# Two more chunks of a depthwise convolution by row pairs, merged operations, and a new order of layer 0

## The diff under test

1. FP = (3, 4) beside FE = (4, 5): the early chunks stay what they were, but chunks (0,3) and (1,4) too go through layer 1 by row pairs. In layer 0 their z is left as one fp32 array where their x was, with no low part (no `k`); layer 1 then splits 25 chunks (23 before) and has 7 plain ones (9 before).
2. PLAN0 is a new string.
3. In layer 1 the pairs' operations work on flat rows: one VectorE operation where there were two, for the low part and for the way out of PSUM (even and odd columns at once), and output in two contiguous halves for each tile. A plain chunk's output leaves PSUM by ScalarE alone.
4. The number of splits after each step is a list, and the places of the differences are new.

```diff
+FP = (3, 4)
+FE_MIN, FP_MIN = min(FE), min(FP)
-STEPS0 = [(ch, -1) for ch in range(CPG)] + [(ch, q) for ch in range(CPG) for q in range(FE[ch])]
+STEPS0 = [(ch, -1) for ch in range(CPG)] + [(ch, q) for ch in range(CPG) for q in (*range(FP[ch]), *reversed(range(FP[ch], FE[ch])))]
+PLAIN0 = [k for k, (ch, q) in enumerate(STEPS0) if q < FP[ch]]
...
-STEPS1 = ([(ch, q) for pair in ((0, 1), (2,), (3,), (4,)) for ch in range(CPG) for q in pair if q < FE[ch]]
-          + [(ch, q) for q in range(FE_MIN, NQ) for ch in range(CPG) if q >= FE[ch]])
-SPLITS = STEPS1[NP0:]
+STEPS1 = ([(0, 0), (0, 1), (1, 0), (1, 1), (0, 2), (1, 2), (1, 3)]
+          + [(ch, q) for q in range(FP_MIN, NQ) for ch in range(CPG) if q >= FP[ch]])
+NP1 = sum(FP)
+SPLITS = STEPS1[NP1:]
...
-SPLIT_SLOT0 = 0
+SPLITS_IN = [2, 2, 1, 2, 2, 2, 2] + [1] * 2 + [2] * 5
...
-    return range(min(NE, max(0, 2 * (s - SPLIT_SLOT0))), min(NE, max(0, 2 * (s - SPLIT_SLOT0) + 2)))
+    return range(sum(SPLITS_IN[:s]), sum(SPLITS_IN[:s + 1]))
...
 PLAN0 = """
-    hhwlAlhxhcrlrumysvophlpiYflopkhfpfpiBkpdigolzfphpgklfgpZolghfigiggphpkofpkgfpopfffgfflkopfpfiggkgp
-    ifopfggigppgkpgiggoffkfofgfkoippfggigk
+    hhwlxluhvprrAlhmsoicoBylzfikhpkpghlppopfipfpflhklgfopdgpYgZhpfkiolggfiffpfkgfhopfpgpgflpopigfpfiko
+    gfggppppfikggggfigogfpfkgofiffkggoig
     """.replace(" ", "").replace("\n", "")
...
-                    A.activation(parts(ch, q)[0][:, :, PAD:], ps0(k), ACT.Identity, scale=scale,
-                                 accum_out=slot(0)).then_inc(s_zhi, 1)
+                    if k in PLAIN0:
+                        A.activation(parts(ch, q)[0][:, :, PAD:], ps0(k), ACT.Identity, scale=scale,
+                                     accum_out=slot(0)).then_inc(s_zhi, 1)
+                    else:
+                        A.activation(raw_of(ch, q), ps0(k), ACT.Identity, scale=ZR[ch],
+                                     accum_out=form_sums[:, ch, q + 1:q + 2]).then_inc(s_zhi, 1)
...
-                    _, even, odd = ps1_pairs(n)
-                    out = paired_out(s)[:, t0:t1]
-                    link(V.scalar_tensor_tensor(out[:, :, 1], odd, KS1[ch], out[:, :, 0], ALU.mult, ALU.add))
-                    V.scalar_tensor_tensor(out[:, :, 0], even, KS1[ch], out[:, :, 0], ALU.mult, ALU.add).then_inc(s_out_v, 1)
+                    out, words = part_out(n), (t1 - t0) * nc_of(q) // 2
+                    V.scalar_tensor_tensor(out, ps1_both(n), KS1[ch], out[:, 1:2].broadcast_to([P, 2, words]),
+                                           ALU.mult, ALU.add).then_inc(s_out_v, 1)
...
-                    af, e = af_of(*SPLITS[k]), e_of(*SPLITS[k])
-                    for r, v in enumerate((evens(raw_of(*SPLITS[k])), odds(raw_of(*SPLITS[k])))):
-                        V.scalar_tensor_tensor(af[:, 1, :, r], v, SZ, af[:, 0, :, r], ALU.mult, ALU.subtract)
+                    af, e = af_flat(*SPLITS[k]), e_of(*SPLITS[k])
+                    V.scalar_tensor_tensor(af[:, 1], raw_flat(*SPLITS[k]), SZ, af[:, 0], ALU.mult, ALU.subtract)
...
-                        pe.wait_ge(s_zlo, b[1] + 1)
+                        if b[1] in PLAIN0:
+                            pe.wait_ge(s_zlo, PLAIN0.index(b[1]) + 1)
+                        else:
+                            pe.wait_ge(s_junk, SUMS_DONE["i", b[1]])
...
 def out_split(s):
-    return TPC // 2 if banks(STEPS1[s][1]) > 1 else TPC
+    return TPC
```

More of the change, by code:

```diff
@@ L45 @@
 FE = (4, 5)
-FE_MIN = min(FE)
+FP = (3, 4)
+FE_MIN, FP_MIN = min(FE), min(FP)
 EARLY_LOADS = [(ch, q) for q in reversed(range(FE_MIN, NQ)) for ch in range(CPG) if q >= FE[ch]]
@@ L186 @@
 AHEAD = 2
-SPLIT_SLOT0 = 0
+SPLITS_IN = [2, 2, 1, 2, 2, 2, 2] + [1] * 2 + [2] * 5
+assert sum(SPLITS_IN) == len(SPLITS)
 def splits_after(s):
-    return range(min(NE, max(0, 2 * (s - SPLIT_SLOT0))), min(NE, max(0, 2 * (s - SPLIT_SLOT0) + 2)))
+    return range(sum(SPLITS_IN[:s]), sum(SPLITS_IN[:s + 1]))
 def tiles_of(s):
     ch, q = STEPS1[s]
-    n = TPC if q < FE[ch] or TPC * nc_of(q) // 2 <= BANK else TPC // 2
+    n = TPC if q < FP[ch] or TPC * nc_of(q) // 2 <= BANK else TPC // 2
     return [(t, t + n) for t in range(0, TPC, n)]
@@ L211, in parts_upto @@
     return sum(p[0] <= s for p in PARTS1)
[L214 to L217, removed]
+E_HOMES = {"spare": [(0, 3), (1, 4), (0, 12), (0, 14)], "bn": [(0, 4)], "big0": [(0, 5), (1, 5), (0, 6)],
+           "big1": [(1, 6), (0, 7), (1, 7), (0, 13)], "store0": [(0, 8), (1, 8), (0, 9), (1, 9), (1, 14)],
+           "store1": [(0, 10), (1, 10), (0, 11), (1, 11), (1, 12), (1, 13), (0, 15), (1, 15)]}
+E_SPACE = {"spare": BIG_WORDS, "bn": 6 * NBN, "big0": BIG_WORDS, "big1": BIG_WORDS, "store0": CHUNK_AT[1], "store1": CHUNK_AT[1]}
+E_FREE_AFTER = {"big0": (0, 1), "big1": (1, 1), "store0": (0, 2), "store1": (1, 2)}
 E_AT = {}
@@ L230, in before_in_channel @@
     ch, q = SPLITS[k]
-    return SPLITS.index((ch, q - 1)) if q > FE[ch] else None
+    return SPLITS.index((ch, q - 1)) if q > FP[ch] else None
 def e_free_after(ch, q):
     home = E_AT[ch, q][0]
-    return STEPS1.index((ch, 1 if home[1] == "big" else 2)) if home in ((ch, "big"), (ch, "store")) else None
+    return STEPS1.index(E_FREE_AFTER[home]) if home in E_FREE_AFTER else None
 def prep_for(step):
@@ L266, in unit_banks @@
         ch, q = STEPS1[PARTS1[u[1]][0]]
-        return banks(q) if q < FE[ch] else 3
+        return banks(q) if q < FP[ch] else 3
     return 1
@@ L397, in conv_kernel @@
         SB, SZ, INV_SN, INV_S2N = col(), col(), col(), col()
-        B0S, KW0S, ZS_ALL, ZSM_ALL, B1_ALL, KW1S, B1S_ALL, PS_UNITS, PS_OFF, BIAS0S, BSQS, G1S, MZCS, RMZS, KS1S, OBS = [col(CPG) for _ in range(16)]
+        B0S, KW0S, ZS_ALL, ZSM_ALL, B1_ALL, KW1S, B1S_ALL, PS_UNITS, PS_OFF, BIAS0S, BSQS, G1S, MZCS, RMZS, KS1S, OBS, ZR_ALL = [col(CPG) for _ in range(17)]
+        ZR = [ZR_ALL[:, ch:ch + 1] for ch in range(CPG)]
         ZS, ZSM, KW0, KW1, BSQ, G1, MZC, RMZ, KS1, OB = [[v[:, ch:ch + 1] for ch in range(CPG)] for v in (
@@ L431, in af_of, with af_flat, raw_flat @@
             v = store[ch][:, CHUNK_AT[q - 1]:CHUNK_AT[q - 1] + TPC * nc_of(q)]
-            return v.bitcast(F16).rearrange("p (h t two k) -> p h t two k", h=2, t=TPC, two=2)
+            return v.bitcast(F16).rearrange("p (h t k two) -> p h t two k", h=2, t=TPC, two=2)
+        def af_flat(ch, q):
+            v = store[ch][:, CHUNK_AT[q - 1]:CHUNK_AT[q - 1] + TPC * nc_of(q)]
+            return v.bitcast(F16).rearrange("p (h w) -> p h w", h=2)
+        def raw_flat(ch, q):
+            return store[ch][:, CHUNK_AT[q]:CHUNK_AT[q] + TPC * nc_of(q)]
         def e_of(ch, q):
@@ L437, in e_of @@
             words = TPC * nc_of(q) // 2
-            buf = {"spare": big[NBIG - 1], "bn": bn, (ch, "big"): big[ch], (ch, "store"): store[ch]}[home]
+            buf = {"spare": big[NBIG - 1], "bn": bn, "big0": big[0], "big1": big[1], "store0": store[0], "store1": store[1]}[home]
             v = buf[:, at:at + words]
@@ L482, in out_at, with part_out @@
             return (edges_flat, at) if space == 0 else (big_all, CPG * BIG_WORDS + at)
-        def paired_out(s):
-            return out_stage(s).rearrange("p (t two k) -> p t two k", t=TPC, two=2)
+        def part_out(n):
+            s, t0, t1 = PARTS1[n]
+            nc = nc_of(STEPS1[s][1])
+            return out_stage(s)[:, t0 * nc:t1 * nc].rearrange("p (two w) -> p two w", two=2)
         def out_stage(s):
@@ L516, in ps1_pairs, with ps1_both @@
             return [psum[:, at + BANK * r:at + BANK * r + (t1 - t0) * half].rearrange("p (t k) -> p t k", k=half) for r in range(3)]
+        def ps1_both(n):
+            s, t0, t1 = PARTS1[n]
+            at, words = (PSUM_AT["step1", n] + 1) * BANK, (t1 - t0) * nc_of(STEPS1[s][1]) // 2
+            return psum[:, at:at + 2 * BANK].rearrange("p (two w) -> p two w", w=BANK)[:, :, 0:words]
         def diagonal_ps(s):
@@ L730, in _ @@
                     link(G.tensor_scalar(f[:, 4:NI], f[:, 4:NI], fix1[:, ch, 9:10], None, ALU.add))
-                if q < FE[ch]:
+                if q < FP[ch]:
                     v = diagonal(*out_at(s), q, first, last)
@@ L734, in _ @@
                     continue
[L735 to L746, removed]
+                buf, at0 = out_at(s)
+                for t0, t1 in tiles_of(s):
+                    half, n = nc_of(q) // 2, min(t1, last) - t0
+                    for odd in range(2):
+                        at = at0 + t0 * 2 * half + odd * (t1 - t0) * half + t0
+                        fix = fix1[:, ch, 0:4].rearrange("p (k two) -> p two k", two=2)[:, odd]
+                        if t1 > last:
+                            w = at + n * (half + 1)
+                            link(G.tensor_tensor(buf[:, w:w + 1], buf[:, w:w + 1], fix[:, 0:1], ALU.add))
+                        v = buf[:, at:at + n * (half + 1)].rearrange("p (t w) -> p t w", w=half + 1)[:, :, 0:2]
+                        ins = G.tensor_tensor(v, v, fix.unsqueeze(1).broadcast_to([P, n, 2]), ALU.add)
```

(35 more changed lines are left out.)

## The program it belongs to

```python
def _conv_ref(x, weight):                  # 16 channels, 2048 x 2048
    xm = jnp.where(causal_mask, x, 0)      # tril
    y = conv_general_dilated(xm, weight[:, None], (1, 1), padding=((5, 0), (5, 5)), feature_group_count=C)
    return jnp.where(causal_mask, y, 0)
def _gn(v, G=8, eps=1e-5):                 # mean and variance over 2 channels x H x W
    ...
x = x + _conv_ref(_gn(x), L0_conv_weight)
x = x + _conv_ref(_gn(x), L1_conv_weight)
```

## Baseline

| what | value |
|---|---|
| time, median of 3 runs | 393.11 us |
| the profiled execution: its time, its span | 393.63 us, 391.8 us |
| TensorE (PE) busy | 377.2 us (96%) |
| VectorE (DVE) busy | 280.7 us (72%) |
| ScalarE (ACT) busy | 219.0 us (56%) |
| DMA, mean | 206 GB/s |
| chain that ended last, by engine | PE 81%, DVE 6%, DMA 5% |

### One profiled run, no edit

How to read it: one execution, slowest core, us unless ns; L and a number is a source line. 1 busy time by engine, 2 the same in 40 slices (tenths; PEclk the granted TensorE clock), 3 DMA queues, 4 the chain that set the end, 5 groups by cost and what they waited for, 6 DMA issues and landing times.

```text
span 391.8 us, 6251 instructions; the slowest of 8 cores (388.3 to 391.8 us)
## 1 busy us (share of the span) xinstructions
PE 377.2 (96%) x2299; PEld 241.3 (62%) x2299; DVE 280.7 (72%) x575; ACT 219.0 (56%) x277; POOL 70.4 (18%) x185
## 2 busy tenths in 40 slices
PE   8999999999999959999999979999999999999994
PEld 3857655877666725555555635555556667865683
DVE  1277787545896887887997658899999887444353
ACT  3455558696873654967868681665565454212222
POOL 2221211110200033122255002303001000001123
PEclk9999999999999969999999989999999999999998
DMA  7999999999976995072999700135578938999532
GB/s 175 300 334 322 319 335 329 336 334 323 346 274 155 290 167 109 0 156 61 211 212 227 243 0 2 50 120 147 206 204 201 283 126 217 241 204 246 205 147 99
DMA packets 16382, 80.85 MB, mean 206 GB/s; under 512 B 2016, under 2 KB 4832, under 8 KB 15584
## 3 DMA queue, kind: packets, MB, share of 16 engines
q1 hardware_dynamic: 16352, 80.46, 72.5%
HBM read 62.62 MB, written 34.59 MB: 248 GB/s over the span
## 4 chain that ended last, share of the span: by engine, by line
PE 81%; DVE 6%; DMA 5%; issue 3%; ACT 3%; POOL 1%; POOLq 0%; ACTq 0%; DVEq 0%
PE psum L1202 58%; PE psum L1369 16%; DMA big<-xs 5%; PE psum L1390 3%; PE psum L1413 3%; PE psum L1252 1%; DVE store L1100 1%; PE psum L1250 1%; DVE big L1070 1%; ACT junk L804 1%; DVE store L1070 1%; ACT big L814 1%; DVE store L1090 1%; ACT store L814 0%; DVE edges L1163 0%
## 5 line engine op out<-in xcount | busy, mean ns | idle before, releaser
L1202 PE MATMUL psum<-store,bands 128*128 128x384 f32 (+25 forms) x416 | 123.1, 439 | 0.1
L1202 PE MATMUL psum<-store,wparts 128*128 128x400 f16 (+21 forms) x696 | 114.9, 323 | 0.1
L1202 PEld LDWEIGHTS psum<-store,wparts 128*128 128x128 f16 x696 | 66.4, 97 | 45.9 <-issue 0.9
L1202 PEld LDWEIGHTS psum<-store,bands 128*128 128x128 f32 x416 | 73.8, 189 | 32.5 <-issue 11.8
L1369 PE MATMUL psum<-store,wparts 128*128 128x336 f16 (+27 forms) x594 | 62.6, 252 | 2.3 <-DVE edges L1163 2.2
L783 ACT ACTIVATE store<-store,sc 128x128 f32<-128x128 f32 (+15 forms) x32 | 37.7, 1197 | 25.7 <-DMA store<-xl 25.5
L1369 PEld LDWEIGHTS psum<-store,wparts 128*128 128x128 f16 x594 | 41.6, 97 | 16.4 <-issue 3.2
L916 DVE BATCH_NORM_STATS2 bn<-store 128x6 f32<-128x512 f32 (+4 forms) x88 | 43.1, 563 | 7.9 <-POOL store L685 7.8
L916 DVE BATCH_NORM_STATS2 bn<-big 128x6 f32<-128x512 f32 (+1 forms) x43 | 26.4, 679 | 30.3 <-DMA big<-xu 30.3
L1202 PE MATMUL psum<-big,wparts 128*128 128x504 f16 (+5 forms) x162 | 35.6, 369 | 4.4 <-ACT store L848 2.5
L867 ACT ACTIVATE big<-psum,sc 128x352 f32<-128x352 f32 (+11 forms) x24 | 17.6, 734 | 39.3 <-PE psum L1369 31.4
(11 more groups left out here) (210 smaller groups left out, 421.9 us busy)
## 6 DMA issues: line engine op xcount, KB each, us to landing
out_u<-xu SPq DMA_DIRECT2D x16, 1023.5 KB, 12.4
big<-xu SPq DMA_DIRECT2D x15, 1023.5 KB, 27.0
store<-xl SPq DMA_DIRECT2D x2, 1032.0 KB, 12.7
store<-xl SPq DMA_DIRECT2D x2, 968.0 KB, 23.4
store<-xl SPq DMA_DIRECT2D x2, 904.0 KB, 28.5
out_l<-big SPq DMA_DIRECT2D x2, 896.0 KB, 5.9
store<-xl SPq DMA_DIRECT2D x2, 840.0 KB, 26.6
store<-xl SPq DMA_DIRECT2D x2, 776.0 KB, 28.2
```

Of the source, the lines that this page charges most:

```text
L1202: ins = T.matmul(out[:, t:t + cnt, o:o + width], wt, src[:, :, p0:p0 + width], start=b not in seen, stop=last_of[b] == n)
```

## Expected

TensorE was taken to bound the kernel nearly everywhere, busy 377.2 of 391.8 us. Gains of 4 + 2.5 + 2 - 1.5 + 4 + 0.3 = 11.3 us gave 382 us, range 377.5 to 388 us.

## Measured

The kernel now needs 2.2% less time.

The changed kernel took 384.69 us (median of 4 runs, 384.36 to 384.80), the kernel before 393.13 us beside it (4 runs): a ratio of 0.9781, 95% interval 0.9769 to 0.9794. It is 8.4 us faster.

The account below looks back on a forecast made before the run.

Parts of the forecast that it names:

- the term for layer 1: Layer 1: chunks (0,3) and (1,4) by row pairs take 12 us instead of 16 us plain, 4 us gained.
- the second gap: Passage between the layers: no 2.16 us wait for a low part, nor the lowered clock behind it, 2 us gained.
- First gap: Layer 0, behind TensorE's fp32 work: the new PLAN0 removes nearly all of the waits of 2.46 and 1.89 us, 4 us.
- The clock: Layer 0, behind the first gap: without the wait the clock stays up, up to 3.4 us more, 2.5 counted.
- The forecast way to slower: Layer-1 pairs: full VectorE makes TensorE wait some 15 us, layer-0 gains lost to loads: 396 us; chance of slower 0.04.

## Review

### Why the prediction was right or wrong

The time, 384.7 us, lies in the range given (377.5 to 388), 2.7 us above the 382 predicted. That it came so near is in part luck: the term for layer 1 was 4.9 us too high, the one for the second gap 2.4 us too low.

**The main cause** of the 8.4 us is the new order of VectorE's and ScalarE's work in layer 0. The old kernel with only the new order string had a ratio of 0.9767 to the kernel before (the whole change: 0.9781), and the new kernel with the old string 0.9995. From the first statistics to the second the slowest core took 113.4 us before and 103.5 us after; all that follows took 0.6 us longer than before.

**First gap, right in size, too simple in its cause.** The prediction took the wait of 4.35 us behind the fp32 work and the half clock behind it as 6.5 us, and put it down to the head of the string, in which the weights and the last results of the early chunks now come first. Measured: 7.0 us. But with the head alone changed in the old kernel the ratio was 1.0023: TensorE began at once, won 5.5 us, and then stood 1.34 us for VectorE's work on the mask and 3.96 us, up to 154.3 us, for the low parts of the first two z of layer 0, which hold PSUM banks; with the half clock behind this wait the stage lost 6.8 us. In the old order TensorE came to these banks late itself and did not wait for them. The new string also brings these low parts forward, done at 146.8 us instead of 154.2.

**The clock, right.** The prediction expected the full clock where the wait goes. Before, the granted clock was 0.66 in 140 to 150 us behind two waits (2.46 and 1.89 us), and after a wait of 2.16 us nine 512-column matmuls took 3.76 us, that is 418 ns each, the pace of 1.2 GHz (512 columns in 427 ns); after the change the same nine took 2.09 us, 232 ns each with the last one's latency in it, near the 213 ns of 2.4 GHz. The Trainium skill, "TensorE: Matmul & The Clock Gate", section "What's actually happening", says that the clock has just these two levels and follows how busy TensorE was; these rows agree with it.

**Second gap, mis-sized.** Predicted for the passage between the layers: 2 us won, 1.5 us taken off for loads that might not come earlier. Measured: from the last layer-0 matmul to the statistics 9.1 us before and 5.5 us after, less 0.65 us that TensorE lost in between, so 2.9 us instead of 0.5. About 1.7 us of the gain in this passage is the clock, and that only on the slowest core: on the other seven the nine matmuls took 2.09 us before as well. The loads did come earlier: VectorE waited up to 2.8 us for one before, and no longer does. In 210 to 220 us the DMA engines were busy 0.61 of the time before, 0.23 after. And the low part at the end is gone: in the new kernel with nine plain chunks, which has it, the wait before the statistics was 1.39 us, not 0.40, and this passage ended 1.0 us later.

**Layer 1, the step that failed.** The prediction gave it 4 us: two chunks at 9/12 of the passes, and 0.3 us at the end. The passes were saved: the plain stretch is 16.05 us shorter, and the two chunks take 6.56 + 6.07 = 12.63 us as pairs (287.07 to 293.63 and 301.57 to 307.64 us), so 3.4 us. Two things that it left out took that and more, and the stage took 0.6 us longer:
- Waits of 4.8 us among the pairs, 2.2 before. The prediction saw that VectorE was full in the plain chunks and thought of splits that are too late for TensorE; what happened is the reverse. Splits were done ahead of need, and the emptying of PSUM stood behind them on ScalarE and VectorE. With only the list of splits a step changed, the waits before the last small chunks shrank to one of 0.66 us, and the kernel took 3.6 us less (0.9689 against 0.9781).
- The merged operations, which the prediction counted as a gain, cost TensorE. They leave even and odd columns side by side, so that a matmul reads every second fp16 word. At 336 columns such a matmul has 310 ns, and 304 with the columns apart; a chunk of 8 x 128 columns takes 4.02 and 3.91 us. From the start of chunk (1,6) to the start of the last chunk that is 1.2 us: 51.92 against 50.70 us, with the same waits inside within 0.02 us. The Trainium skill, "Advanced Engine Details and Errata", section "SBUF Cachelines", says that accesses that stay in one 16-byte line run at full performance. Every second fp16 word stays in a line four times running, and still these matmuls are 2% longer; here the measurement decides. For VectorE the merger was worth 0.2 us a chunk: one operation of 1408 words took 1.68 us, two of 704 took 0.95 each.

The sum as measured on the trace of the slowest core: 7.0 + 2.9 in layer 0, -0.6 in layer 1 and the end, 9.3 us from the first statistics on; the stage ahead of them was 0.4 us longer in the profiled run, which makes the 8.9 us between the two spans.

The forecast way to slower, VectorE's splits with 15 us of waits, did not come: 11 splits were ready when the first pair began, and the waits among the pairs were 4.8 us.

**Open:** how much laying the columns apart is worth once the waits among the pairs are gone. With the columns apart in the new kernel, the stretch from the second statistics to the end took 156.0 us on the four cores that kept the clock, against 156.7; on the other four the clock fell behind a wait of 2.36 us, and it took 157.6 to 157.7. Columns apart and later splits were not tried together. The old kernel with the new order (0.9767) was also faster than the new one with two more plain chunks (0.9817), which differs from it by the merged operations and what goes with them. From the first statistics on they took 260.5 to 260.7 and 260.7 to 260.9 us, so nearly all of these 2 us lies ahead of the first statistics (124.6 and 126.2 us on their slowest cores), and why is not known.

### What to carry to other kernels

A wait that is taken away shows the next one only when TensorE gets there: look, for every buffer that the freed engine will need sooner, where its release stands in the other engines' programs, and move these releases too. An engine that both prepares work far ahead and empties PSUM should prepare less just where a short stage begins; here two splits on ScalarE and VectorE stood in front of one emptying, and TensorE waited 1.86 us. Before operations are merged on a slack engine, ask what the merged layout does to the one that sets the time.

### What was not expected of the hardware

Reading every second fp16 word as a matmul's moving data made it about 2% longer: 310 against 304 ns at 336 columns, and at 512 columns 387 against 378 ns (the new kernel with nine plain chunks against the kernel before, both for parts in `store` of one shape); at 64 columns there was no difference (191 and 192 ns).

A wait's length alone did not decide whether the clock fell. With the columns apart, all eight cores waited 2.35 to 2.37 us ahead of chunk (0,4) in one and the same execution: on four of them three 384-column matmuls behind it took 0.65 us and the clock stayed full, on the other four the granted clock fell to 0.66 (on the slowest of these the three took 1.08 us), and the stretch from the second statistics to the end became 1.6 to 1.7 us longer. A wait of 1.86 us at the same place, in the new kernel, left the clock full. And ahead of the first layer-1 matmuls a wait of 2.16 us halved it in the kernel before (nine 512-column matmuls in 3.76 us), one of 2.13 us in the new kernel with the old order did not (2.09 us).
